# Six of the second block's sixteen expert sums on GpSimd, sliced last output products, and gate products ahead of tiles

## What was changed

GpSimd sums tiles 17, 18, 22, 26, 29 and 30 of the second block beside 8 to 15 of the first; its `combine` now picks `z` or `zl` and counts its own tiles. VectorE sums the other ten. In VectorE's list gate products 29, 30 and 31 stand behind fewer tiles. The output products of the last chunk (`last_down`) run slice by slice over the four token tiles, each slice as soon as its remainder is there; before, they waited for all four slices. SyncE issues all sixteen loads of `zl` before the first store. The waits of the last addition and of the stores count both engines' tiles.

```diff
+        POOL_TILES = [*range(8, 16), 17, 18, 22, 26, 29, 30]
+        DVE_TILES = [i for i in range(2 * NT) if i not in POOL_TILES]
...
+            def last_down(c):
+                for mi in range(SM):
+                    pe.wait_ge(q["hlo_done"], SM * c + mi + 1)
+                    for t in range(4):
+                        ins = mm3(pe, tb[t // 2][:, (t % 2) * D:(t % 2 + 1) * D], [u[:, mi, t * P:(t + 1) * P] for u in hT],
+                                  [u[:, mi, :] for u in dw], mi == 0 and t % 2 == 0, mi == SM - 1 and t % 2 == 1)
+                        if mi == SM - 1 and t % 2 == 1:
+                            ins.then_inc(q["down_done"], 1)
+
             def down(c):
                 lap = c // NCH
-                pe.wait_ge(q["hlo_done"], SM * (c + 1))
+                if c < 2 * NCH - 1:
+                    pe.wait_ge(q["hlo_done"], SM * (c + 1))
...
+                if c == 2 * NCH - 1:
+                    last_down(c)
+                    return
...
             def add_shared(c):
                 if c == 2 * NCH - 1:
-                    dve.wait_ge(q["x_done"], NT + 8)
+                    dve.wait_ge(q["x_done"], len(DVE_TILES))
+                    dve.wait_ge(q["xp_done"], len(POOL_TILES))
...
             add_shared(5)
             combine(16)
             hidden(28)
-            for n in range(17, 21):
-                combine(n)
+            combine(19)
+            hidden(29)
+            combine(20)
+            combine(21)
+            combine(23)
             add_shared(6)
-            hidden(29)
-            combine(21)
-            combine(22)
+            combine(24)
             hidden(30)
-            combine(23)
-            combine(24)
+            combine(25)
             hidden(31)
-            for n in range(25, 32):
-                combine(n)
+            combine(27)
+            combine(28)
+            combine(31)
             add_shared(7)
...
             def combine(I):
-                zi = z[I % ZS]
-                pool.wait_ge(z_in[I % ZS], 16 * (I // ZS + 1))
+                lap, i, n = I // NT, I % NT, POOL_TILES.index(I)
+                zi = (z[I % ZS], zl[i])[lap]
+                if lap == 0:
+                    pool.wait_ge(z_in[I % ZS], 16 * (I // ZS + 1))
+                else:
+                    pool.wait_ge(zl_in[i], 16)
                 pool.tensor_tensor(zi[:, 0:2 * D], zi[:, 0:2 * D], zi[:, 2 * D:4 * D], ALU.add).then_inc(q["zp_chain"], 1)
-                pool.wait_ge(q["zp_chain"], 2 * (I - 8) + 1)
+                pool.wait_ge(q["zp_chain"], 2 * n + 1)
                 pool.tensor_tensor(zi[:, 0:D], zi[:, 0:D], zi[:, D:2 * D], ALU.add).then_inc(q["zp_chain"], 1)
-                pool.wait_ge(q["zp_chain"], 2 * (I - 8) + 2)
-                pool.wait_ge(q["x_added"], 2 * (I // 4 + 1))
-                pool.tensor_tensor(x[:, I, :], x[:, I, :], zi[:, 0:D], ALU.add).then_inc(q["xp_done"], 1)
+                pool.wait_ge(q["zp_chain"], 2 * n + 2)
+                pool.wait_ge(q["x_added"], 2 * (NCH * lap + i // 4 + (0 if I >= 2 * NT - 4 else 1)))
+                pool.tensor_tensor(x[:, i, :], x[:, i, :], zi[:, 0:D], ALU.add).then_inc(q["xp_done"], 1)
...
-            for n in range(24, 32):
-                hidden_low(n)
+            hidden_low(24)
+            hidden_low(25)
+            hidden_low(26)
+            hidden_low(27)
+            combine(17)
+            combine(18)
+            combine(22)
+            hidden_low(28)
+            hidden_low(29)
+            combine(26)
+            hidden_low(30)
+            hidden_low(31)
+            combine(29)
+            combine(30)
...
-            for n in range(16, 21):
+            for n in range(16, 32):
                 load_z(n)
-            store_x(0)
-            load_z(21)
...
-            load_z(30)
-            load_z(31)
+            for n in range(0, 8):
+                store_x(n)
             for n in range(8, 16):
                 store_x(n)
```

More of the change, by code:

```diff
@@ L2413, in store_x @@
             def store_x(i):
+                own, count = (DVE_TILES, "x_done") if NT + i in DVE_TILES else (POOL_TILES, "xp_done")
                 if i < 12:
-                    sp.wait_ge(q["x_done"], 8 + i + 1)
+                    sp.wait_ge(q[count], own.index(NT + i) + 1)
                     sp.wait_ge(q["x_added"], 2 * (NCH + i // 4 + 1))
                 else:
-                    sp.wait_ge(q["x_done"], 8 + NT)
+                    sp.wait_ge(q["x_done"], len(DVE_TILES))
+                    sp.wait_ge(q["xp_done"], len(POOL_TILES))
                     sp.wait_ge(q["x_added"], 2 * (NCH + 3) + (i - 12) // 2 + 1)
```

## What the kernel has to compute

```python
x = x + 0.5 * ffn(layernorm(x))      # first block
x = x + attention(layernorm(x))
x = x + 0.5 * ffn(layernorm(x))      # second block

def moe_forward(x, ...):
    flat = x.reshape(N, D)                       # 256 tokens at a time, D = 256
    ...                                          # top 4 of 64 experts for each token, at most 32 tokens an expert
    out = jnp.zeros_like(flat).at[tok_table.reshape(-1)].add((y * w_table[..., None]).reshape(-1, d))
    sg = jnp.einsum('nd,sfd->nsf', flat, sh_gate_w)
    su = jnp.einsum('nd,sfd->nsf', flat, sh_up_w)
    return out + jnp.einsum('nsf,sdf->nd', jax.nn.silu(sg) * su, sh_down_w)
```

## Baseline

| what | value |
|---|---|
| time, median of 3 runs | 1175.96 us (1175.11 to 1176.4) |
| the profiled execution: time, span | 1173.86 us, 1172.1 us |
| busy over the span: TensorE, VectorE, ScalarE, GpSimd | 1084.9, 806.2, 615.0, 337.0 us |
| VectorE busy 1130-1140, 1140-1150, 1150-1160, 1160-1172 us | 8.14, 9.72, 9.65, 7.38 us |
| GpSimd busy in the same stretches | 5.30, 2.69, 2.88, 0.00 us |
| TensorE busy in the same stretches | 9.74, 9.12, 2.99, 5.52 us |
| last TensorE instruction ends | 1165.52 us |
| last VectorE instruction ends | 1167.69 us |
| GpSimd's last four `hidden_low`, start | 1144.33, 1145.95, 1150.94, 1155.52 us |
| DMA rate 1140-1150, 1150-1160 us | 359, 295 GB/s |

### One profiled run, no edit

The page is one execution under the profiler, slowest core; times in us unless marked ns, Lnnn a source line. Parts: engine busy times, 40 slices in busy tenths (PEclk is TensorE's granted clock), DMA queues, the critical chain, the costliest instruction groups (busy, mean ns, idle before and its releaser), DMA issues.

```text
span 1172.1 us, 19528 instructions
## 1 busy us (share of the span) xinstructions
PE 1084.9 (93%) x6986; PEld 914.1 (78%) x6988; DVE 806.2 (69%) x1914; ACT 615.0 (52%) x1314; POOL 337.0 (29%) x268
## 2 busy tenths in 40 slices
PE   4967889999999999999999999999999999985795
PEld 3744777888888888888888888888888888763474
DVE  7922378877777777777777777777777779971248
ACT  6423247655555655565555555555555556532321
POOL 2465548620122123012201310320042002144431
PEclk9978899999999999999999999999999999997797
DMA  9866442110021003103100310110010000345646
GB/s 345 314 213 238 167 162 72 37 41 1 1 108 41 1 1 109 41 1 104 46 1 1 108 42 1 37 41 1 1 37 1 1 1 19 108 160 161 216 162 220
DMA packets 32448, 98.51 MB, mean 84 GB/s; under 512 B 7648, under 2 KB 15072, under 8 KB 30304
## 3 DMA queue, kind: packets, MB, share of 16 engines
q1 hardware_dynamic: 27168, 79.42, 19.3%
q0 software_dynamic: 3072, 9.44, 2.5%
q10 hardware_dynamic: 2112, 8.39, 1.8%
HBM read 68.93 MB, written 28.31 MB: 83 GB/s over the span
## 4 chain that ended last, share of the span: by engine, by line
PE 77%; DVE 9%; issue 6%; POOL 4%; ACT 2%; another core or an unknown queue 1%; DMA 0%; DVEq 0%; ACTq 0%; POOLq 0%
PE b_t L490 9%; PE b_p L107 7%; PE b_p L105 7%; PE b_p L106 7%; PE b_s L105 5%; PE b_s L106 5%; PE b_s L107 5%; PE b_o L105 5%; PE b_o L106 5%; PE b_o L107 5%; PE b_out L107 2%; PE b_out L105 2%; PE b_out L106 2%; PE b_y L429 2%; PE tb L414 2%
## 5 line engine op out<-in xcount | busy, mean ns | idle before, releaser
L2181 POOL TENSOR_TENSOR v<-vs,v 128x512 fp32r<-128x512 f32 x64 | 82.4, 1287 | 594.0 <-ACT v L1056 594.0
L1064 ACT ACTIVATE pr<-b_s,nmax 128x512 f32<-128x512 f32 x256 | 175.3, 687 | 111.2 <-DVE junk L1678 68.4
L1678 DVE TENSOR_SCALAR_CACHE_REDUCE junk<-b_s 128x512 bf16<-128x512 f32 x256 | 175.6, 687 | 54.3 <-PE b_s L107 54.0
L1683 DVE TENSOR_TENSOR prT<-b_t,prT 128x512 fp32r<-128x512 f32 x256 | 166.4, 684 | 64.8 <-ACT prT L1071 64.6
L1071 ACT ACTIVATE prT<-b_t 128x512 fp32r<-128x512 f32 x256 | 141.7, 596 | 71.5 <-PE b_t L490 58.9
L1701 DVE SCALAR_TENSOR_TENSOR x<-b_out,rinv,x 128x256 f32<-128x256 f32 x256 | 111.5, 477 | 74.0 <-PE b_out L107 73.7
L490 PE MATMUL b_t<-ident,pr 128*128 128x128 f32 x1024 | 135.5, 272 | 1.1 <-ACT pr L1064 0.9
L490 PEld LDWEIGHTS b_t<-ident,pr 128*128 128x128 f32 x1024 | 118.3, 140 | 13.2 <-ACT pr L1064 1.3
L105 PE MATMUL b_p<-xT,w 128*128 128x512 f32 x256 | 110.2, 431 | 0.0
L105 PE MATMUL b_o<-prT,v 128*128 128x512 f32 x256 | 102.6, 401 | 0.9 <-DVE prT L1683 0.7
L105 PE MATMUL b_s<-kT,qT 128*128 128x512 f32 x256 | 102.4, 400 | 0.5 <-ACT pr L1064 0.5
(11 more groups left out here) (169 smaller groups left out, 2488.0 us busy)
## 6 DMA issues: line engine op xcount, KB each, us to landing
raw<-in_experts SPq DMA_DIRECT2D x32, 768.0 KB, 5.1
raw_cs<-in_heads SPq DMA_DIRECT2D x16, 1024.0 KB, 5.0
zrows<-zero ACTq DMA_DIRECT2D x4, 2048.0 KB, 15.1
z<-zrows SPq DMA_DIRECT2D x16, 512.0 KB, 4.8
zrows<-zero SPq DMA_DIRECT2D x4, 2048.0 KB, 12.4
zl<-zrows SPq DMA_DIRECT2D x16, 512.0 KB, 5.3
rows<-xn SPq DMA_DIRECT2D x8, 512.0 KB, 10.9
x<-in_x SPq DMA_DIRECT2D x4, 512.0 KB, 5.9
```

The source lines that it names most:

```text
L1064: act.activation(pr[u % 2][:, i, :], b_s[i % 2][:], ACT.Exp, bias=nmax[:, u % 2, i:i + 1], scale=SCALE, accum_out=rsum[:, u % 2, i:i + 1]) ...
L1678: dve.tensor_scalar(junk[i % 2][:], b_s[i % 2][:], -SCALE, None, ALU.mult, ALU.min, accum_out=nmax[:, u % 2, i:i + 1]).then_inc(q["nmax_re ...
L1683: dve.tensor_tensor(prT[i % 2][1][:], b_t[i % 2][:], f32(prT[i % 2][0][:]), ALU.subtract).then_inc(q["pt_lo"], 1)
L2181: pool.tensor_tensor(lo, vs[half][:].rearrange("p t f -> p (t f)"), f32(hi), ALU.subtract).then_inc(q["v_lo"], 1)
```

## Expected

The prediction took nearly serial VectorE and GpSimd work from 1136 us as the bound: 33 us plus 1 to 2 us lost put the last addition some 4 us later; 1175.96 + 4 gives about 1179.8 us, range 1173 to 1183.5 us.

## On the chip

About level: a run takes 0.32% more time than it did.

The changed kernel takes 1178.45 us (median of 15 runs, 1176.75 to 1182.47) against 1175.23 us for the kernel before (median of 16): the ratio is 1.0032, 95% interval 1.0022 to 1.0042, so 3.2 us more.

What follows compares the result with a forecast made beforehand.

Steps and rivals of the forecast that it cites:

- single stretched additions: VectorE's 256-wide addition at 1146.21 us took 1.41 instead of 0.42 us, ending 0.28 us after GpSimd's: read as mutual exclusion.
- VectorE sets the end there: From about 1134 to 1167 us VectorE bounds the kernel, 97% busy from 1140 to 1160 us; TensorE is done before.
- off the path: In the second block, sliced last products don't set the end; uninterrupted loads and earlier gate products only help VectorE's path.
- The size of the serial work: From 1136 us on, GpSimd's tiles 16 us, its subtractions 5 us and VectorE's nine tiles 12 us: 33 us together.
- The loss: From 1136 us on, 1 to 2 us lost where GpSimd waits for gate products now standing behind stretched tiles.
- The end that "stays": After the last addition starts, the 1.3 us of that addition and the stores behind it stay as they were.
- the base: The time of the kernel before, taken as 1175.96 us, to which 4 us were added.
- The other side: Engines overlap except in single collisions; GpSimd's queue ends near 1160 us, time about 1169.5 us; faster by over 0.2%: 0.14.

Runs made afterwards that it cites:

- second trace: The changed kernel, unchanged, profiled once more because its first trace came 5 us late to the stretch: 1176.77 us, span 1174.9 us.

## Afterwards

### Why the prediction of 1179.8 us was right, and where its terms were off

**The main cause.** The change costs 3.2 us (1178.45 against 1175.23 us) because VectorE's additions of the tiles and GpSimd's additions and subtractions, all with every operand in SBUF, don't run side by side: while one runs, the other engine's is held until it ends. VectorE's ten remaining tiles took 30.6 us where its sixteen had taken 28.7 us. Shown by a square of four kernels: moving the six tiles costs 3.2 us with SBUF operands (1175.26 to 1178.45 us) and gains 4.4 us when VectorE's additions read one operand from PSUM (1173.32 to 1168.93 us), with the same lists of instructions and the same unheld durations. The prediction read this from single stretched additions of the kernel before, and that step held.

The Trainium skill says the same on its page "SBUF — State Buffer", section "Who interferes with whom": "A DVE instruction with two SBUF inputs contends with a GpSimd instruction that reads SBUF" (DVE is VectorE). The trace agrees: a 0.42 us addition took 1.40 us and ended 0.29 us after GpSimd's, while one with a PSUM input kept its 0.42 us.

**VectorE sets the end there.** Right. It was 34.60 us busy in the 35.30 us before the last addition. With everything but the moved tiles the kernel took 1175.26 us, the same as before: earlier gate products, sixteen loads at once, and last output products that let TensorE end 9.5 us sooner in that kernel (1156.0 against 1165.52 us) are all off the path, as forecast.

**The size of the serial work.** Too large. The prediction had the last addition 4 us later; counted from the addition of chunk 5 it came 1.9 us later (33.45 to 35.34 us, and 35.33 us in a second trace). The prediction added up recorded durations: 16 us for GpSimd's six tiles, 5 for its four subtractions, 12 for nine tiles of VectorE, and 1 to 2 us lost in waits. But of a held instruction only a part of its usual duration lies after the other engine's end, so adding whole durations counts time twice. What lies after the other engine's end, in the changed kernel, is:

- on VectorE 0.55 us of a wide addition and 0.29 us of a quarter-size one (1153.56 + 1.77 = 1155.33 us against GpSimd's end at 1151.88 + 2.90 = 1154.78 us, and 1156.73 against 1156.44 us), so 0.55 + 0.29 + 0.29 = 1.13 us a tile and 10.2 us for nine, not 12;
- on GpSimd 1.15 us of a wide addition and 0.60 us of a quarter-size one (1146.37 against VectorE's end at 1145.22 us, and 1146.45 + 0.81 = 1147.26 against 1146.66 us), so 2.35 us a tile and 14.1 us for six, not 16; and 1.14 us of a subtraction (the second of two ends at 1154.78 us, VectorE's addition between them at 1152.24 + 1.40 = 1153.64 us), so 4.6 us for four, not 5.

That makes 28.9 us instead of 33. The loss was sized too small: in the second trace, where the addition of chunk 5 starts at 1132.99 us as it did before the change (1132.95 us), 32.3 us pass from 1136 us to the last addition at 1168.32 us, so 3.4 us are left instead of 1 to 2 us. Most of it is work of VectorE on PSUM during which GpSimd stands idle: the addition of chunk 6 (1.2 us) and gate products 30 and 31 (0.6 us each), in three waits of GpSimd of 1.6, 2.1 and 1.6 us. So the serial terms were 4.1 us too large and the loss 1.9 us too small.

**The end that "stays".** Wrong. The prediction left the last addition and the stores as they were. The stores did stay, but the span ended 6.68 and 6.58 us after the start of the last addition, against 5.70 us. It is about 1 us more wherever GpSimd's last instruction comes late: with all tiles on VectorE and one tiny GpSimd instruction behind the last tile this stretch grew from 5.77 to 7.05 us, with none of the moved sums. So 1.9 + 1.0 = 2.9 us are placed by the traces, against 3.2 us measured (2.6 to 4.9 us by the interval); the rest is within it. Which instruction in the closing of the program takes the extra microsecond no trace here shows.

So the number is near in part by luck: 4.1 us too much in the serial terms stand against 1.9 us too little in the loss and 1 us too little in the end. The time was 1.35 us under the forecast. Of these 0.73 us are the base, for which the prediction had three runs (1175.96 us against 1175.23 us in sixteen); it forecast 3.8 us more than the kernel before, and 3.2 us were measured.

**The other side.** The strongest way to a faster kernel was that the engines overlap and the time is 1169.5 us. It didn't happen, but the kernel with PSUM operands shows its price: free of the exclusion, the same lists take 1168.93 us. That the two agree so well is partly luck, since the last addition came earlier than forecast (25.3 us after the addition of chunk 5, not 27) and the end was 1.1 us longer (6.82 us).

### What to carry to other kernels

Before moving elementwise work from VectorE to GpSimd, look where both engines' operands lie. Here all were in SBUF and the work was serial, so moving tiles that cost VectorE 1.5 us and GpSimd 2.8 us made the kernel slower, however idle GpSimd looked. A duration that exceeds its usual value and ends a fixed 0.28 to 0.29 us after the other engine's instruction is the sign, and a few such rows in the kernel before were enough to foresee the loss. To price it, count on both engines the exclusive part of an instruction, not its recorded duration, add the time in which one engine works on PSUM while the other has nothing to do, and expect an engine that works up to the end to lengthen the closing too.

### What the runs showed of the hardware that wasn't expected

The program's closing is longer when GpSimd finishes late: from the start of the last addition to the end of the span it was 5.70, 5.77 and 5.77 us in three kernels where GpSimd's last sum or remainder ended over 9 us earlier, and 6.58 to 7.05 us in four traces where it ended within half a microsecond of that addition's start. In all seven traces the bytes of the last stores have landed some 3.6 us after that start, so the extra time lies behind them.

The five additions that GpSimd's remainders hold in the kernel with all tiles on VectorE cost 28.8 - 24.5 = 4.3 us of VectorE's busy time, but freeing them shortened the stretch only from 33.48 to 31.18 us: 1.8 of the other 2.0 us went into three waits of VectorE for ScalarE's silu (0.57, 0.62 and 0.59 us), which the holds had hidden.
